# First attention: value products in three groups of four units, with a slot table for the additions

### What is the reference?

```python
q = jnp.einsum('bsd,hqd->bhsq', x, w_q)
k = jnp.einsum('bsd,hqd->bhsq', x, w_k)
v = jnp.einsum('bsd,hvd->bhsv', x, w_v)
scores = jnp.einsum('bhsq,bhtq->bhst', q, k)
causal = jnp.triu(jnp.ones((s, s), dtype=bool), k=1)
masked = jnp.where(causal, -jnp.inf, scores)
weights = jax.nn.softmax(masked / jnp.sqrt(jnp.float32(dq)), axis=-1)
out = jnp.einsum('bhst,bhtv->bhsv', weights, v)
cat = out.transpose(0, 2, 1, 3).reshape(b, s, -1)
return jnp.einsum('bsf,df->bsd', cat, w_o)
```

### What was edited?

The value products (lines 619 to 634) are issued in three groups of four units, at slot 4, at slot 8 and, for the last group, at slot 0 of the next step; before they were six groups of two units, at slots 2, 4, 6, 8, 10 and 0. The first half's sums move from slot 7 to slot 8, behind the second group; those of the second half stay at slot 2. The additions into the running sums take their slots from a table, where before each came two slots after its unit. The second projection of keys for n0 moves from slot 9 to slot 10, and the copies of the outputs and one reciprocal move by one slot.

```diff
--- before.py
+++ after.py
@@ -170,21 +170,22 @@
 
 
 Q1_SLOT, K1_SLOT, V_SLOT = 0, 1, (3, 5)
-Q0_SLOT, K0_SLOT = 4, 9
+Q0_SLOT, K0_SLOT = 4, 10
 SPLIT_W_SLOT, SPLIT_X_SLOT = 2, (1, 6)
 TURN1_SLOT = 10
 
 
-GROUPS = NU // 2
-PV_SLOT = {2: 0, 4: 1, 6: 2, 8: 3, 10: 4}
+PV_UNITS = 4
+GROUPS = NU // PV_UNITS
+PV_SLOT = {4: 0, 8: 1}
 
 
 RING = 5
 ADDS = [n for n, (c, j) in enumerate(UNITS) if j > 0]
-ADD_LAG = 2
-SUM_SLOT = (7, 2)
-TAKE_SLOT = (5, 1)
-INVERT_SLOT = (10, 5)
+ADD_SLOT = {1: 5, 2: 5, 3: 6, 5: 9, 6: 9, 7: 10, 8: 10, 9: 11, 10: NU, 11: NU + 1}
+SUM_SLOT = (8, 2)
+TAKE_SLOT = (6, 2)
+INVERT_SLOT = (11, 5)
 NORM_SLOT = (2, 9)
 WO_SLOT, WO_GROUPS = 7, ST_N // 2
 FOLD = BANK // P
@@ -295,10 +296,11 @@
 
         def late_add(eng, n3, n2, n, h):
 
-            if n3 is not None and n + NU - ADD_LAG < NU:
-                add(eng, n3, n + NU - ADD_LAG, h)
-            if n2 is not None and n - ADD_LAG in ADDS:
-                add(eng, n2, n - ADD_LAG, h)
+            for unit in ADDS:
+                if n3 is not None and ADD_SLOT[unit] == n + NU:
+                    add(eng, n3, unit, h)
+                if n2 is not None and ADD_SLOT[unit] == n:
+                    add(eng, n2, unit, h)
 
         @block.gpsimd
         def _(pool):
@@ -618,15 +620,17 @@
 
             def output(n2, p, g):
 
-                for n in (2 * g, 2 * g + 1):
+                units = range(PV_UNITS * g, PV_UNITS * (g + 1))
+                for n in units:
                     c, j = UNITS[n]
                     if j == 0:
 
                         pe.wait_ge(s["out_done"], n2 * 2 + c + 1)
-                    if is_diag(c, j):
-                        pe.wait_ge(s["masked"], n2 * (2 * ST_N) + 2 * j + 2)
-                pe.wait_ge(s["exp_done"], n2 * N2 + 4 * g + 6)
-                for n in (2 * g, 2 * g + 1):
+                masks = [j for c, j in (UNITS[n] for n in units) if is_diag(c, j)]
+                if masks:
+                    pe.wait_ge(s["masked"], n2 * (2 * ST_N) + 2 * masks[-1] + 2)
+                pe.wait_ge(s["exp_done"], n2 * N2 + 2 * PV_UNITS * (g + 1) + 2)
+                for n in units:
                     c, j = UNITS[n]
                     a = first_col(c, j)
                     for h in range(2):
```

### What did one profiled run look like?

One profiled execution on the slowest core, in us unless ns is written; L12 is line 12 of the kernel. 1 busy time (PEld: TensorE's weight loads), 2 busy tenths in 40 slices (PEclk: granted clock), 3 DMA queues, 4 the chain that ended last, 5 costly groups with the idle time before them and its releaser, 6 DMA issues. The chain is left out here.

```text
span 2649.7 us, 45024 instructions
## 1 busy us (share of the span) xinstructions
PE 2298.3 (87%) x13112; PEld 1473.3 (56%) x13112; DVE 1721.0 (65%) x4524; ACT 1482.3 (56%) x3260; POOL 1042.7 (39%) x1792
## 2 busy tenths in 40 slices
PE   4899999999999999999837599999999757999990
PEld 3666666666666667666424233333333555888880
DVE  6777774777557773777258677777777275444445
ACT  3666664666556664666338477777777543333332
POOL 0255442555345543455407222222222104555554
PEclk8999999999999999999869699999999877999995
DMA  2011110011101010111124311111111432111115
GB/s 91 17 29 26 30 24 20 20 30 30 25 20 30 26 29 15 25 25 29 27 72 164 106 36 36 36 35 36 30 25 36 156 122 76 51 53 51 53 47 194
DMA packets 140876, 131.20 MB, mean 50 GB/s; under 512 B 74272, under 2 KB 110880, under 8 KB 139488
## 3 DMA queue, kind: packets, MB, share of 16 engines
q1 hardware_dynamic: 131552, 109.64, 13.9%
q0 software_dynamic: 9088, 18.70, 2.4%
HBM read 87.44 MB, written 33.75 MB: 46 GB/s over the span
## 5 line engine op out<-in xcount | busy, mean ns | idle before, releaser
L1275 ACT ACTIVATE b_P<-b_SC 128x512 f32<-128x512 f32 (+3 forms) x768 | 328.6, 497 | 162.7 <-PE b_SC L1378 161.4
L294 POOL TENSOR_TENSOR a_A<-a_A,a_P 128x512 f32<-128x512 f32 (+3 forms) x320 | 307.3, 960 | 280.4 <-PE a_O L633 261.0
L463 ACT ACTIVATE a_P<-a_SC 128x512 f32<-128x512 f32 (+3 forms) x640 | 292.2, 469 | 173.6 <-PE a_SC L616 166.7
L521 DVE CUSTOM_DVE_ANT_0 a_MX<-a_MX,a_causal 128x128 f32<-128x128 f32 (+3 forms) x512 | 248.3, 501 | 150.2 <-PE a_MX L689 144.7
L1217 POOL TENSOR_SCALAR_AFFINE_SELECT b_P<-b_P 128x128 f32<-128x128 f32 x512 | 147.5, 294 | 442.7 <-ACT b_P L1275 432.1
L333 POOL TENSOR_SCALAR_AFFINE_SELECT a_P<-a_P 128x128 f32<-128x128 f32 x448 | 170.3, 386 | 338.5 <-ACT a_P L463 334.4
L615 PE MATMUL a_SC<-a_QR,a_KR 128*128 128x512 f32 (+3 forms) x768 | 296.9, 390 | 5.2 <-DMA a_QS<-a_minusT 3.2
L1325 DVE CUSTOM_DVE_ANT_0 b_MX<-b_MX,b_causal 128x128 f32<-128x128 f32 (+3 forms) x512 | 248.7, 498 | 80.4 <-PE b_MX L1427 77.9
L689 PE MATMUL a_MX<-a_KR,a_QR 128*128 128x512 f32 (+3 forms) x768 | 270.4, 361 | 27.9 <-DVE a_peak L521 24.2
L1427 PE MATMUL b_MX<-b_K,b_Q 96*128 96x512 bf16 (+3 forms) x768 | 251.3, 339 | 42.5 <-ACT b_Q L1286 14.2
L616 PE MATMUL a_SC<-a_QS,a_KS 65*128 65x512 f32 (+3 forms) x768 | 266.0, 350 | 0.0
(11 more groups left out here) (277 smaller groups left out, 4602.6 us busy)
## 6 DMA issues: line engine op xcount, KB each, us to landing
a_inv<-inv_rows SPq DMA_DIRECT2D x128, 128.0 KB, 3.0
stack_rows<-p_stk SPq DMA_DIRECT2D x32, 480.0 KB, 2.7
a_W<-in_w_pair SPq DMA_DIRECT2D x34, 384.0 KB, 3.7
b_stk<-stack_rows SPq DMA_DIRECT2D x136, 96.0 KB, 2.2
W<-in_w SPq DMA_DIRECT2D x8, 1024.0 KB, 7.5
c_E<-done_rows SPq DMA_DIRECT2D x8, 1024.0 KB, 6.8
n_x<-in_x SPq DMA_DIRECT2D x4, 1024.0 KB, 10.1
a_fold<-a_total SPq DMA_DIRECT2D x256, 1.0 KB, 1.8
```

Source lines behind the costliest of these rows:

```text
L294: eng.tensor_tensor(acc[h][c][:, a:], acc[h][c][:, a:], buffer(n, h)[:, a:], ALU.add).then_inc(added[h], 1)
L463: act.activation(buffer(n, h)[:, a:], SC[h][:, a:], ACT.Exp, scale=DH1 ** -0.5).then_inc(s["exp_done"], 1)
L521: dve.tensor_tensor_reduce(MX[c % MAX_BANKS1][:, 0:w], MX[c % MAX_BANKS1][:, 0:w], causal[:, BANK - w:], 1.0, 3 * NEG, ALU.add, ALU.max, p ...
L1275: act.activation(probs[k % RING2][:, a:], SC[k % SCORE_BANKS][:, a:], ACT.Exp, scale=DH2 ** -0.5).then_inc(s["exp_done"], 1)
```

### How fast was the old version?

| what | value |
|---|---|
| time, median of 3 runs | 2652.44 us (2651.32 to 2653.33) |
| span of the profiled execution (its own measure of the time) | 2649.7 us |
| TensorE matmuls busy, whole span | 2298.3 us, 87% |
| VectorE, ScalarE, GpSimd busy, whole span | 65%, 56%, 39% |
| stretch 500 to 537 us: TensorE / VectorE / ScalarE / GpSimd busy | 36.24 / 27.04 / 24.14 / 18.96 us of 37 |
| the same stretch: granted TensorE clock | 1.00 of full speed |
| 400 to 1200 us: longest wait of TensorE, in total | maxima for VectorE, 14.6 us in 38 waits |

### Faster or slower?

New time over old: 1.0976, so slower.

The changed kernel took 2912.91 us (median of 4 runs, 2894.18 to 2920.5) against 2652.08 us for the kernel before on the same chip: slower by a factor of 1.0976, with a 95% interval of 1.0955 to 1.0997. Forecast were 2730 us and a range of 2630 to 2785.

The account below looks back on a forecast made before the run. TensorE was taken to bound the first attention. New waits of 3.8 us less 0.9 us saved gave net 2.9 us per step, 87 us over some 30 steps; less a little for overlap, 2730 us, range 2630 to 2785.

Parts of the forecast that it names:

- The saving per merged group: TensorE's switches into and out of value products: three groups fewer save about 0.3 us each, 0.9 us per step.
- Lost cover for ScalarE's copies: TensorE loses work that hid copies: waits of about 1.3 us after key projection, 0.8 at slot 3, 1.1 at slots 6-7.
- The four additions of 1.29 us on GpSimd: GpSimd's additions in slots 9 and 10 delay a mask that the last group needs: about 0.6 us.
- The key projection at slot 10: TensorE has about 2.6 us of work against some 3.3 us of copies, plus VectorE's split: a wait of about 1.3 us.
- The clock: TensorE in the first attention: taken at full clock, with no term for a lower clock in the sum.

Follow-up runs that it names:

- with groups of two units: The changed kernel with its value products put back into six groups of two units, additions' table and other moved slots kept: 2805.73 us, 1.0597 times the kernel before.

### Why was the prediction right in direction and wrong in size?

The main cause: value products in groups of four hold back the additions of the exponentials into the running sums. A step of the pipeline has 12 slots, one for each unit of scores, and units 4 to 11 belong to the second half of the queries. The first addition of that half needs the product of unit 4, which now comes only at slot 8. The additions of units 5 to 8 then run in slots 9 and 10, on VectorE and GpSimd at once, and the exponentials of units 10 and 11, the turned maxima, the split of the keys and the last masks wait behind them. With the additions cut to their last 128 columns (most of the sums left out), in an otherwise unchanged order, the kernel took 2749.7 us instead of 2912.9 us: 163 of the 261 us. About half of that was idle time of TensorE (74 us by the profiles) and half its clock (83 us of busy time). The additions' new slots alone, put into the kernel before, cost 106 us.

- **The saving per merged group** (0.3 us each, 0.9 us a step) agrees with the rows. The products of units 0 to 3 took 2.31 us in one group and 0.80 + 1.65 us in two, the switch into a group costs 0.09 us and the one out of it 0.11 us: about 0.34 us for each group fewer, 1.0 us a step.
- **Lost cover for ScalarE's copies**, the forecast's reason for a slower kernel, was right as a mechanism. The value projection at slot 3 waited 0.93 us for the copy of the sums, with 0.31 us just ahead of it (0.8 us forecast), and the scores of slot 7 waited 0.82 us for exponentials (1.1 us forecast). With short additions and the key projection at its old slot, these, 0.16 us ahead of the second half's sums and 0.8 us for exponentials at slot 11 are the waits of a step, and the kernel took 2722.1 us, 71 us over the kernel before. That this is close to the 78 us forecast for the whole is luck: of the forecast's terms only 0.8 and 1.1 us of waits, less the 0.9 us saved, belong to that kernel, which is 1.0 us a step or 30 us, and the wait at slot 11 was not among them.
- **The four additions of 1.29 us on GpSimd**, forecast to cost 0.6 us through the mask behind them, are the step that failed. The prediction followed GpSimd's queue to the mask and left out VectorE's, and it took each addition at its duration alone. VectorE's additions took 1.57 us each at slot 9, not 0.69 us. Through the exponentials they gave TensorE a wait of 0.75 us at slot 11, and through the turned maxima they lengthened one at slot 0 from 1.11 us (with short additions) to 1.77 us; neither wait is in the sum. The mask wait itself was only 0.18 us in the step shown, since the scores' wait comes ahead of it and hides it; with the late additions alone it was 1.5 us a step.
- **The key projection at slot 10** was forecast as a wait of 1.3 us for the split of the keys. TensorE did wait there, but mostly for the row of maxima, since the turn of the maxima now stands behind the key projection: with short additions 1.11 us for the row and 0.17 us for the split. The size was about right and the path was another. With the projection back at slot 9 and the additions whole the kernel took 2837.4 us, 76 us less; with short additions the same move brought 28 us. The place mattered more behind late additions, mostly by the clock: with whole additions the first attention got 69 us shorter by it, and 51 us of these were busy time.
- **The clock** was put at nothing, and in size it is the largest miss. The forecast took every matmul at full speed. For a step it had 3.8 us of new waits; the step shown had 4.6 us of them, and 3.4 us of clock: TensorE, busy up to then but for 2.5 us of waits in slots 11 and 0, got a clock of 0.55 over 7.6 us. Over the first attention it was 0.92 instead of 0.99, some 107 us of the 256 us. The clock is no cause apart from the order of the work, since with short additions it was 0.98, but the sum of the waits does not give it either: with groups of two units TensorE was idle for 121 us at a clock of 0.92, with short additions for 130 us at 0.98. That waits brought it down is read from their order, and no run changed the clock alone. What makes some waits do so and others not stays open.

The Trainium skill, "SBUF — State Buffer", section "SBUF: two separate sides", says that a VectorE instruction with two inputs in SBUF and a GpSimd instruction that reads SBUF exclude each other, and that the later one blocks until the first is done. The trace agrees in direction: VectorE's addition of 512 columns goes from 0.69 us alone to 1.57 us beside GpSimd's, GpSimd's from 1.28 to 1.48 us, and with GpSimd's additions short VectorE's mean fell from 1,297 to 893 ns. A full block would put two additions of each engine one behind another, 3.94 us by the times alone; the four took 3.51 us (621.81 to 625.32 us), so some of the work overlapped. The runs show the slowdown and not the port.

The Trainium skill, "TensorE: Matmul & The Clock Gate", section "A second HAM failure mode: psum-queue depth-cycling", describes a kernel in which frequent short idle times between groups of matmuls made the clock swing between its two levels. The trace agrees: no single wait in the step was over 1.8 us, and the clock still fell once. It need not fall with such waits: with short additions, several waits of 0.2 to 1.1 us in a step went with a clock of 0.98 over the first attention.

### What carries over to other kernels?

Merging work on the bounding engine saves its switches (here 1.0 us a step) but moves every consumer of that work to the merged place. Follow each of the queues that get a burst, VectorE's as well as GpSimd's, and price two engines that add at once by rows in which they do. Waits on TensorE that come every step can also cost clock, which belongs in the sum as a term of its own. Its size doesn't follow from the total of the waits: here 162 us of added waits went with 107 us of lost clock, and with short additions 88 us of added waits with some 15 us. Until a profile is there, give it a range, from nothing up to what rows at the lower clock show.

### What did the runs show of the hardware that had not been expected?

- The granted clock fell to 0.55 over a stretch of 7.6 us although no wait in the step was longer than 1.8 us and TensorE was busy for 6.43 of the 8.96 us before.
- The clock did not follow TensorE's idle time. Over the first attention it was 0.92 at 121 us idle (groups of two units, late additions) and 0.98 at 130 us idle (groups of four, short additions).
- Additions of two 512-column operands in SBUF on VectorE and GpSimd at the same time took 3.15 us for two on VectorE and 2.96 us for two on GpSimd, against 0.69 and 1.28 us each alone. Even with GpSimd's additions at 128 columns, VectorE's mean was still 893 ns; GpSimd's multiplication for the concatenated output runs beside VectorE's additions too, and no run took it away.
